# Four stacked cross-attention blocks: the idle matmuls ahead of chain steps and attentions are left out

### What is the reference?

```python
def reference(x, ctx_768, ...):
    # L0: self-attention and cross-attention (heads of 64), feed-forward with gelu
    h = h + attention(ln1(h), ln1(h), wq1, wk1, wv1, wo1, bo1)
    h = h + attention(ln2(h), context, wq2, wk2, wv2, wo2, bo2)
    h = h + (lin * gelu(gate)) @ w_ff2 + b_ff2          # lin, gate = ln3(h) @ w_ff1 + b_ff1
    # L1: one head; text and audio projected, scores, softmax, W_out, layer norm
    x = ln(softmax(ln(text_p) @ ln(audio_p).T * scale) @ audio_p @ W_out + b_out + x)
    # L2: self-attention and cross-attention (heads of 8), MLP with gelu
    x = x + mha(ln1(x), ln1(x)); x = x + mha(ln2(x), context); x = x + mlp(ln3(x))
    # L3: RMS norm, rotary embedding, unit queries and keys, cross-attention (heads of 8)
    return x + softmax(unit(rot(q)) @ unit(rot(k)).T * sqrt(8)) @ v @ wout
```

### Which lines change?

The table, the helper and its calls are taken out; with them goes the wait for the split weights of `wtext` that stood ahead of the four attentions. All other instructions stay, in their order.

```diff
-IDLE_PRODUCTS = {
-    ("mid1", 0, "ln3"): 14, ("mid1", 0, "down"): 4, ("mid1", 0, "text_t"): 11, ("mid1", 0, "s0"): 5,
-    ("mid1", 0, "pv"): 4, ("mid1", 0, "wout"): 5, ("mid1", 0, "m1_t"): 32, ("mid1", 0, "qkv0"): 6, ("mid1", 0, "qt0"): 8,
-    ("mid2", 0, "nat_t"): 4, ("mid2", 0, "wo"): 3, ("mid2", 0, "m2_t"): 13, ("mid2", 0, "q"): 7, ("mid2", 0, "qt0"): 8,
-    ("mid3", 0, "nat_t"): 4, ("mid3", 0, "wo"): 3, ("mid3", 0, "m3_t"): 13, ("mid3", 0, "down"): 8,
-    ("mid3", 0, "q"): 5, ("mid3", 0, "qt0"): 24,
-    ("cross0", 0, "start"): 5, ("self2", 0, "start"): 6, ("cross2", 0, "start"): 9, ("l3", 0, "start"): 9,
-}
...
-            def idle_products(key):
-
-                for _ in range(IDLE_PRODUCTS.get(key, 0)):
-                    nc.tensor.matmul(SC[2][:, :], split["wtext"][0][:, :], split["wv1"][0][:, 0:512], start=True, stop=True)
-
...
             def turn_normalised(chain, s, norm_name, content, blocks=QB):
 
-                idle_products((chain, s, content))
                 pe.wait_ge(sem["hat"], NORM[chain, s, norm_name])
...
                 yield "nat_t"
-                idle_products((chain, s, "nat_t"))
...
             def attention(ph):
-                if IDLE_PRODUCTS.get((ph.name, ph.s, "start")):
-                    split_ready("wtext")
-                    idle_products((ph.name, ph.s, "start"))
                 for key in PHASE_AFTER.get(ph.name, ()):
```

More of the change, by code:

```diff
@@ L569, in turn_heads @@
                 yield "wo"
-                idle_products((chain, s, "wo"))
                 pe.wait_ge(sem[bank_read((chain, s, "nat_t"))], FILL[chain, s, "nat_t"])
@@ L602, in turn_queries @@
                     if r == 0:
-                        idle_products((chain, s, "qt0"))
                         pe.wait_ge(sem[f"{chain}_q_low"], 1)
@@ L707, in chain @@
                     yield "down"
-                    idle_products((name, s, "down"))
                     pe.wait_ge(sem[bank_read((name, s, "l1"))], FILL[name, s, "l1"])
@@ L723, in chain @@
                         yield f"s{qb}"
-                        idle_products((name, s, f"s{qb}"))
                         pe.wait_ge(sem["split"], SPLIT[name, s, "text"])
@@ L737, in chain @@
                     yield "pv"
-                    idle_products((name, s, "pv"))
                     pe.wait_ge(sem[bank_read((name, s, "p1"))], FILL[name, s, "p1"])
@@ L749, in chain @@
                     yield "wout"
-                    idle_products((name, s, "wout"))
                     project_out(name, s, "wout", 1, out_t[s], lambda j: wout1[:, :])
@@ L755, in chain @@
                         yield f"qkv{qb}"
-                        idle_products((name, s, f"qkv{qb}"))
                         pe.wait_ge(sem["split"], SPLIT[name, s, "m1"])
@@ L797, in chain @@
                     yield "q"
-                    idle_products((name, s, "q"))
                     pe.wait_ge(sem["split"], SPLIT[name, s, "m2"])
```

### What does the profiler show before the change?

The page is one execution under the profiler, slowest core; times in us unless marked ns, Lnnn a source line. Parts: engine busy times, 40 slices in busy tenths (PEclk is TensorE's granted clock), DMA queues, the critical chain, the costliest instruction groups (busy, mean ns, idle before and its releaser), DMA issues.

```text
span 347.0 us, 5245 instructions; the slowest of 8 cores (339.8 to 347.0 us)
## 1 busy us (share of the span) xinstructions
PE 299.7 (86%) x1914; PEld 223.3 (64%) x1914; DVE 183.4 (53%) x424; ACT 171.4 (49%) x390; POOL 28.3 (8%) x50
## 2 busy tenths in 40 slices
PE   1778889989899999999967987978979978999994
PEld 0658677766777777687755765845737534677542
DVE  0545977626677657624555668723498711345002
ACT  0525676623566666617112543681317763336880
POOL 1100680002000000001120100000000000010000
PEclk9998999999999999999967999599987996999999
DMA  7992000000000000000000000000000000000000
GB/s 153 307 328 86 2 0 2 2 0 0 2 1 2 1 2 0 3 2 0 0 0 2 1 1 0 2 0 2 0 0 3 0 2 0 2 1 0 2 0 17
DMA packets 2459, 8.04 MB, mean 23 GB/s; under 512 B 705, under 2 KB 1442, under 8 KB 2050
## 3 DMA queue, kind: packets, MB, share of 16 engines
q1 hardware_dynamic: 2434, 7.70, 7.5%
HBM read 7.57 MB, written 0.13 MB: 22 GB/s over the span
## 4 chain that ended last, share of the span: by engine, by line
PE 67%; DVE 16%; ACT 7%; issue 4%; DMA 3%; POOL 1%; SPq 0%; DVEq 0%; POOLq 0%; ACTq 0%
PE scores L519 9%; PE heads_out L960 8%; PE turned L509 6%; DVE nmax L1802 4%; PE turned L879 4%; PE chain_bank L580 4%; PE heads_out L893 3%; PE scores L856 3%; PE scores L467 3%; PE scores L468 3%; PE scores L469 3%; DMA values<-fold_dram 3%; ACT m_and_query_masks L1038 2%; PE chain_bank L509 2%; DVE xhat L1422 2%
## 5 line engine op out<-in xcount | busy, mean ns | idle before, releaser
L1802 DVE TENSOR_REDUCE nmax<-scores 128x1 f32<-128x512 f32 (+1 forms) x96 | 63.7, 684 | 14.0 <-PE scores L856 9.5
L519 PE MATMUL scores<-wv_hi,wtext_hi 128*128 128x512 f32 x210 | 55.7, 410 | 0.0
L519 PEld LDWEIGHTS scores<-wv_hi,wtext_hi 128*128 128x128 f32 x210 | 39.0, 195 | 7.2
L1286 ACT ACTIVATE probs<-scores,nmax 128x256 f32<-128x256 f32 (+1 forms) x64 | 36.6, 577 | 3.6 <-DVE nmax L1802 3.6
L1306 ACT ACTIVATE probs_t<-turned 128x512 f32<-128x512 f32 x48 | 26.4, 596 | 11.9 <-PE turned L879 10.9
L509 PE MATMUL turned<-first,probs 128*128 128x128 f32 x192 | 29.1, 274 | 0.7 <-ACT probs L1286 0.5
L1920 POOL TENSOR_TENSOR rstd<-var_eps,minus_half 128x2 f32<-128x2 f32 (+1 forms) x10 | 7.3, 732 | 244.5 <-DVE var_eps L1415 235.3
L509 PEld LDWEIGHTS turned<-first,probs 128*128 128x128 f32 x192 | 23.1, 141 | 5.8 <-ACT probs L1286 1.7
L1844 DVE COPY out_t<-heads_out 128x256 f32<-128x256 f32 x12 | 5.1, 423 | 40.4 <-PE heads_out L893 21.1
L960 PE MATMUL heads_out<-probs_t,values 128*64 128x256 f32 x192 | 24.3, 387 | 2.3 <-issue 2.3
L1038 ACT ACTIVATE m_and_query_masks<-scores 32x256 fp32r<-32x256 f32 x32 | 12.0, 375 | 16.4 <-PE scores L509 16.1
(11 more groups left out here) (298 smaller groups left out, 596.3 us busy)
## 6 DMA issues: line engine op xcount, KB each, us to landing
kept<-kept_dram SPq DMA_DIRECT2D x1, 1536.0 KB, 25.1
values<-fold_dram SPq DMA_DIRECT2D x1, 1024.0 KB, 8.7
kept<-kept_dram SPq DMA_DIRECT2D x1, 1024.0 KB, 17.1
rows<-rows_dram SPq DMA_DIRECT2D x1, 960.0 KB, 13.2
keys<-fold_dram SPq DMA_DIRECT2D x1, 896.0 KB, 14.7
keys<-late_dram SPq DMA_DIRECT2D x1, 528.0 KB, 12.2
values<-wv_dram SPq DMA_DIRECT2D x1, 512.0 KB, 10.3
keys<-late_dram SPq DMA_DIRECT2D x1, 384.0 KB, 17.6
```

The costliest lines, as they stand in the source:

```text
L519: nc.tensor.matmul(SC[2][:, :], split["wtext"][0][:, :], split["wv1"][0][:, 0:512], start=True, stop=True)
L1286: last = nc.scalar.activation(out, src, ACT.Exp, bias=nmax[:, h * QB + qb:h * QB + qb + 1], accum_out=sums[:, qb, h:h + 1])
L1802: nc.vector.tensor_reduce(out, src, AX.X, ALU.max, negate=True).then_inc(sem["attention_max"], 1)
```

### How long did it take before?

| | |
|---|---|
| time, median of 3 runs | 352.04 us (348.62 to 374.3) |
| span of the profiled execution (slowest core, 7) | 347.0 us (all cores: 339.8 to 347.0) |
| TensorE busy | 299.7 us, 86% |
| VectorE busy | 183.4 us, 53% |
| ScalarE busy | 171.4 us, 49% |
| mean granted TensorE clock, cores 0 to 7 | 0.967 0.963 0.972 0.967 0.979 0.953 0.949 0.945 |

### Did it help?

Run time went up by 3.8%.

The kernel takes 362.22 us (median of 4 runs, 360.07 to 363.13); the kernel before, run beside it, 350.68 us. Without the one disturbed run of before (374.3 us) the ratio is 1.038, 95% interval 1.035 to 1.042: slower, by some 13 us. The profiled execution has a span of 361.4 us; the eight cores run from 352.5 to 361.4 us at a mean granted clock of 0.840 to 0.863, where before it was 0.945 to 0.979.

The account below looks back on a forecast made before the run. TensorE was taken to bound the attentions, and a serial chain of small products and norms or masks the kernel between them. 352 - 3 (overshoot) + 9 (chains) + 2 (attentions) = 360 us, range 351 to 369 us.

Parts of the forecast that it names:

- the idle matmuls lie inside the waits: Idle products between and ahead of attentions: 31 us on the chain is a ceiling, since norms would release TensorE about then anyway.
- The overshoot: Over all places, idle products outlasting their wait: an estimated 3 us, which the change gives back.
- The chains: Three middle chains: without idle products most should run at 1.2 GHz, stretching some 20 us of real products; 9 us more.
- The attentions: Attentions that start cold add perhaps 2 us; self2 and cross2 begin bound by VectorE's maxima, l3 by ScalarE's exponentials.
- Waking from a wait: Rival in the half-products experiment: TensorE starts slowly after real waits whatever its clock; ratio 1.033 or more; no chance given.

### Why the direction was right and the forecast rise too small

- **The main cause.** Without the idle matmuls the granted TensorE clock falls to its low level in the chains between the attentions and at the starts of `cross0` and of the last attention, and the products that remain there take up to 1.8 times as long. In `mid1`, `mid2` and `mid3` a core without them showed a mean clock of 0.60 to 0.71 where a core with them showed 1.00; four products of the MLP took 2.08 us instead of 1.13 us. The cause is shown by putting back half of them: with those of `mid1` and of the starts of `cross0` and `self2` alone the kernel took 353.3 us, with those of the later stages alone 355.04 us, beside 347.26 us with all, and each stage with its idle products had the clock and the length of before while the others had those of after. The Trainium skill, "TensorE: Matmul & The Clock Gate", Part 1, says that the throttled clock is the default and that activity releases it; the trace agrees in so far as the same chains were granted 1.00 with the idle matmuls and 0.60 to 0.71 without, between the two levels of 0.50 and 1.00.
- **That the idle matmuls lie inside the waits.** The prediction said that 31 us of them on the chain of waits are a ceiling and not a gain, as the chain runs through a wait's filling even where that ends just in time. That held: with 13 of them ahead of one norm's transposes those started 3.69 us after the step before, without them 3.68 us.
- **The overshoot: mis-sized.** The prediction gave back 3 us for idle matmuls that outlast their wait. Three places were found, with together 1.4 us: with half of the products, at an unchanged clock of 1.00, the down projection of `mid3` started 1.96 us after the product ahead of it, not 2.71 us, the first scores of `self2` 1.46 us and not 1.85, the down projection of `mid1` 1.13 us and not 1.37. The other steps of `mid3` took the same time with and without to 0.1 us wherever the clock was the same.
- **The chains: mis-sized the other way.** Forecast 9 us; the three chains grew by 7.6, 1.4 and 1.6 us, 10.6 us, and this is what is left after the overshoot is given back. The forecast estimated some 20 us of real products in the chains; without the idle matmuls counted, TensorE was busy for 41.6 us in them before (27.8, 4.7 and 9.1 us, a core at a clock of 1.00) and for 57.2 us after (38.1, 7.2 and 11.9 us). The first carries most because most of the products stand there: among them those of two softmax and projection steps, and the keys of the later attentions, which the one queue runs in between.
- **The attentions.** Forecast 2 us, measured 4.2: `cross0` 1.4, `self2` 0, `cross2` 0.8, `l3` 2.0 us. The forecast named the last three and left out `cross0`, which had 5 idle matmuls ahead of it too: without them its first scores took 0.63 us instead of 0.40, and with them put back it took 61.2 us again on all cores, for 62.6. `self2` had lost its clock at the start before the change already, on seven of eight cores (a mean of 0.79 to 0.80; the eighth kept 1.00 and took 22.5 us for 24.8 to 25.1). The prediction held a slow TensorE to cost `l3` little while ScalarE's exponentials bound it; but the clock stayed low for some 9 us (0.56), into the part in which TensorE has both scores and outputs to do. With idle matmuls put back only ahead of `mid3`'s last transposes and of `l3`, that attention took 21.2 us again, for 23.2.
- **Waking from a wait** as a rival cause falls: with half of the idle matmuls at every place, TensorE idled for 8.4 of the 24.8 us of `mid3` at a clock of 1.00, and the stage was 0.7 us shorter than with all of them. On one core of that run the clock fell in `mid3` and was kept at the start of `l3`; there the two took 26.5 and 21.2 us, for 24.8 and 23.0 to 23.1 us on the seven others.
- **The sum.** The forecast rise was 8 us (3 given back, 9 and 2 added). In the traces it was 14.8 us, as 10.6 us net stand in the chains where 6 were forecast and 4.2 us in the attentions where 2 were; the times moved by some 13 us. The forecast time, 360 us, came close to the 362.22 us partly by luck: it set out from 352 us, and the measured rise sets out from near 350 us.

What stays open: `cross2` came back to 39.5 us with the idle matmuls of the later stages put back together, and which of them did it was not isolated. In `mid1` the overshoot could be read only at places where the clock stayed high with half of the products.

### What carries over to other kernels?

Work whose result nobody reads can pay on TensorE where a serial chain of small products waits for other engines: read the granted clock of each stage, not the busy share, and judge such filling by whether the next real product starts later than its releaser ended. The filling must last no longer than the wait, at the clock that it will itself run at: 24 of them took 5.68 us at the high clock and 7.31 us when they had to begin at the low one. Half of the filling kept about half of the gain here (1.018 against 1.038), all of it in one stage and little in another, so the number is to be set place by place.

### What did the runs show of the hardware that was not expected?

- The clock was granted at 1.00 for the whole of `mid3` with TensorE busy in 16.39 of 24.80 us, but at 0.64 for the start of `l3` right behind it, in the same run, with 8.56 of 9.40 us busy: a stretch's own busy share does not tell its clock. Shortly ahead of its fall, in the last 6.60 us of `mid3`, TensorE had been busy for 2.48 us; and at the low clock the same products are busy for longer, so that the high share behind it is in part an effect of the clock.
- A stage that had lost its clock did not pass the loss on: with `mid1` at 0.66, `mid2` and `mid3` behind it stood at 1.00 and took 14.5 and 25.5 us, as before.
